# Two attention and feed-forward layers on eight cores: the order of TensorE's work changed in five stages

## The chip, the cores and the metric

One Trainium2 chip with eight cores. Every core runs the same program on its own 4 of the 32 batches; the cores exchange nothing. The metric is the device time in microseconds of the slowest core, lower is better. TensorE does the matrix products (PE in the profile, PEld its weight loads), VectorE (DVE), ScalarE (ACT) and GpSimd (POOL) do the rest, and the SP queue issues all transfers.

## What is computed

Four blocks in a row, each added to its input `x` (batch, 128 tokens, 128 features):

```python
x = x + xattn(layernorm(x), ctx, L0)        # 16 heads of 64, 77 context rows of 96
x = x + moe(layernorm(x), L0)               # 16 experts, 4 chosen in 2 of 4 groups, relu squared, 2 shared units
x = x + xattn(layernorm(x), ctx, L1)
x = x + attention_then_dense_moe(layernorm(x), L1)

def xattn(x, c):  q, k, v = x @ Wq, c @ Wk, c @ Wv; return softmax(q k^T / 8) v @ Wo + bo
def moe(x):       w = router(x @ gate.T); return sum_e w[e] * relu(x @ up[e].T)**2 @ down[e].T + shared
def attention_then_dense_moe(x):
    x = x + softmax((x Wq + bq)(x Wk + bk)^T / sqrt(128)) (x Wv + bv) Wo + bo
    g = softmax(x @ Wg + bg);  return x + sum_e g[e] * (relu(x W1[e] + b1[e]) W2[e] + b2[e])
```

All inputs and outputs are float32. A product that needs more than one pass is done as three products of a high part and a low part (`split3`): high by high, high by low, low by high. So most tensors exist twice, `_h` (a rounded copy, made by ACT) and `_l` (what is left, made by DVE or POOL).

## The kernel before, in words

Each engine has its own list of instructions, written out by hand; the engines wait on semaphores only. There is no planner: the order of the calls in the functions of an engine's block is its queue. The eight banks of PSUM are given out by hand as well (`bank(b, ...)`, `KEYS_AT`, `WQ_BANK`, `TOK_BANK`, `WO_BANK`, `BANK1`), and a product that writes a bank waits for the copy that last read it.

*An attention* (`L` is 0 or 1) first multiplies the query and key weights of each head (`fused`, for the first attention `fused_pair`, which takes the two heads of a chunk in turns, each on 64 of the 128 rows). With the context these give eight key blocks (`keys`, copied to `kp_h` by ACT and `kp_l` by DVE). Eight items follow (a batch and half of its heads; item `j` of pair `j // 4`). In slot `k`, TensorE does the transposes of item `k - 2`'s weights (`weights_T`), the scores of item `k`, and the weighted values of item `k - 2` (`attended`); DVE does sums and reciprocal of item `k - 1`, then maxima of item `k` and the subtraction; ACT the exponentials and the copies; POOL scales the weights (`normed`, 308 columns twice). `values` are products that fill in: those with `ahead` stand behind the scores, the others at the slot's end (`x0_fill`, `x1_fill`). `projected(L, b)` is the output product of a batch.

*The first feed-forward* (`f0`) transposes the normalised tokens, makes the router's logits, ten up products (`f0_up`), the weight of each expert for each token (the router, a chain of small DVE operations, ends in `cw`), its transposes (`f0_weight_T`) and their copy `cwT`, spreads these over the hidden units (`f0_spread`), and does ten down products. ACT or POOL squares the hidden units (`SQ_ON_POOL`), DVE multiplies them by the spread weights (`weighted`, from chunk 2 on), ACT rounds them (`f0_hi`), DVE or POOL makes the low part (`low`, `f0_low`). The second attention's fused products, its first key blocks and values are put in between.

*The second feed-forward* (`f1`) begins inside the second attention's last slots: tokens, queries and keys, scores and softmax of the first pair of batches, then 32 up and 32 down products in the order of the list in `f1`; the second pair's attention is put between the first of them. Weight pieces are rounded by ACT (`w_hi`) and their low parts made by POOL or DVE (`w_lo`) as they come into `raw`.

`warm`, `keep_clock` and `keep_f1_clock` are products whose result nobody reads.

## Time and profile before

| | us |
|---|---|
| median of 3 runs (lowest, highest) | 203.54 (202.86, 221.4) |
| profiled execution | 203.95 |
| its span, slowest core (fastest core) | 202.1 (200.8) |
| TensorE busy | 191.8 |
| DVE busy | 153.2 |
| ACT busy | 131.7 |
| POOL busy | 74.2 |

The profiled execution's time is the span of its slowest core and 1.85 us around it. Busy time counts the union of an engine's records; a matmul's record reaches beyond the point at which the next one starts, so waits of TensorE are better read from starts than from gaps. The stages of the profiled core: first attention's items from 18.9, first feed-forward from 65, second attention's items from 101.5, second feed-forward's up products from 143.9, the end at 202.1.

### The profile page before, as it was taken

The numbers are of one execution on the slowest core, as the hardware profiler recorded it, in microseconds if no ns is written. First come the engines' busy times: TensorE is split into PE (matmuls) and PEld (weight loads), VectorE is DVE, ScalarE is ACT, GpSimd is POOL, SyncE is SP. The second block draws the span as 40 slices with busy tenths as digits, with TensorE's granted clock in tenths as the row PEclk, the third lists the DMA queues.
The fourth block names the chain that finished last, engine by engine and source line by source line (L and its number), as shares of the span: only waits on it lengthen the run. The fifth ranks groups of instructions, "written<-read, shape, count | busy, mean of one in ns | idle before, by whom it ended". The sixth has DMA issues, their size and how long they took to land.

```text
span 202.1 us, 3863 instructions; the slowest of 8 cores (200.8 to 202.1 us)
## 1 busy us (share of the span) xinstructions
PE 191.8 (95%) x1372; PEld 156.5 (77%) x1372; DVE 153.2 (76%) x325; ACT 131.7 (65%) x254; POOL 74.2 (37%) x95
## 2 busy tenths in 40 slices
PE   7798999999999998999999999999999999999994
PEld 2476867789989895665876889888898979887773
DVE  0177898687784899887788786774587888999984
ACT  2157787665570679684758886566399789966630
POOL 0010285255240103544409977585200015432220
PEclk9999999999999999999999999999999999999998
DMA  5987585000023000000033302303403008200001
GB/s 86 228 191 179 111 230 152 0 2 5 0 104 107 0 3 0 0 0 2 9 74 110 101 28 81 103 6 104 107 0 100 10 8 214 94 0 2 0 0 52
DMA packets 16565, 13.15 MB, mean 65 GB/s; under 512 B 3625, under 2 KB 14451, under 8 KB 16419
## 3 DMA queue, kind: packets, MB, share of 16 engines
q1 hardware_dynamic: 16547, 12.91, 24.5%
q8 instruction: 11, 0.18, 0.4%
q14 instruction: 7, 0.06, 0.1%
HBM read 12.63 MB, written 0.28 MB: 64 GB/s over the span
## 4 chain that ended last, share of the span: by engine, by line
PE 71%; DVE 12%; ACT 7%; DMA 3%; issue 2%; POOL 1%; SPq 1%; DVEq 0%
PE banks L80 15%; PE banks L81 12%; PE banks L82 12%; PE banks L590 7%; PE banks L560 7%; PE banks L540 6%; DMA ctx_raw<-in_ctx 3%; PE banks L484 2%; DVE kp_l L1532 1%; PE banks L651 1%; ACT x_prob L1123 1%; DVE x_prob L1482 1%; DVE f_w_l L1698 1%; DVE x_mx L1475 1%; ACT kp_h L1114 1%
## 5 line engine op out<-in xcount | busy, mean ns | idle before, releaser
L1921 POOL TENSOR_TENSOR x_prob<-x_prob,x_ri 128x308 f32<-128x308 f32 x32 | 21.7, 699 | 27.7 <-DVE x_ri L1490 27.6
L1341 ACT ACTIVATE f_h<-banks,f_cols 128x256 f32<-128x256 f32 (+1 forms) x48 | 24.5, 547 | 6.6 <-PE banks L82 5.4
L1777 DVE TENSOR_TENSOR f_hl<-f_h,f_hh 128x512 fp32r<-128x512 f32 x32 | 22.7, 721 | 2.7 <-ACT f_hh L1348 2.1
L2006 POOL TENSOR_TENSOR f_acc<-f_acc,f_part 128x256 f32<-128x256 f32 (+1 forms) x10 | 11.4, 1138 | 34.8 <-ACT f_acc L1394 19.1
L80 PE MATMUL banks<-f_hh,f_w_h 128*128 128x256 f32 (+1 forms) x58 | 20.5, 353 | 1.0 <-POOL f_hl L1953 0.4
L1129 ACT COPY x_pT<-banks 77x512 f32<-77x512 f32 x32 | 17.2, 581 | 6.6 <-PE banks L540 6.4
L80 PE MATMUL banks<-xh,f_w_h 128*128 128x256 f32 (+1 forms) x58 | 20.3, 351 | 0.6 <-ACT f_h L1207 0.4
L81 PE MATMUL banks<-xl,f_w_h 128*128 128x256 f32 (+1 forms) x58 | 19.3, 333 | 0.0
L81 PE MATMUL banks<-f_hl,f_w_h 128*128 128x256 f32 (+1 forms) x58 | 19.3, 332 | 0.0
L82 PE MATMUL banks<-f_hh,f_w_l 128*128 128x256 f32 (+1 forms) x58 | 19.2, 331 | 0.0
L82 PE MATMUL banks<-xh,f_w_l 128*128 128x256 f32 (+1 forms) x58 | 19.2, 331 | 0.0
L540 PE MATMUL banks<-ident,x_prob 128*77 128x128 f32 x128 | 18.0, 277 | 0.5 <-POOL x_prob L1921 0.5
L560 PE MATMUL banks<-x_pT,v 77*64 77x128 f32 x256 | 17.5, 279 | 0.4 <-ACT x_pT L1129 0.4
L540 PEld LDWEIGHTS banks<-ident,x_prob 128*77 128x77 f32 x128 | 14.4, 147 | 3.7 <-POOL x_prob L1921 3.4
L560 PEld LDWEIGHTS banks<-x_pT,v 77*64 77x64 f32 x256 | 13.6, 136 | 4.1 <-ACT x_pT L1129 1.9
L590 PE MATMUL banks<-wo,x_oT 128*128 128x128 f32 x128 | 16.5, 280 | 0.0
L1488 DVE TENSOR_REDUCE x_rs<-x_prob 128x8 f32<-128x616 f32 x16 | 12.6, 789 | 4.8 <-ACT x_prob L1123 4.7
L590 PEld LDWEIGHTS banks<-wo,x_oT 128*128 128x128 f32 x128 | 15.1, 192 | 1.0 <-issue 1.0
L80 PEld LDWEIGHTS banks<-f_hh,f_w_h 128*128 128x128 f32 x58 | 10.9, 188 | 6.2 <-issue 2.0
L1475 DVE TENSOR_REDUCE x_mx<-banks 128x8 f32<-128x616 f32 x16 | 12.5, 781 | 2.7 <-PE banks L82 2.7
L1123 ACT ACTIVATE x_prob<-x_prob 128x616 f32<-128x616 f32 x16 | 11.5, 719 | 4.5 <-DVE x_prob L1482 4.2
L1532 DVE TENSOR_TENSOR kp_l<-banks,kp_h 128x616 fp32r<-128x616 f32 x16 | 12.6, 789 | 2.4 <-ACT kp_h L1114 2.3
(235 smaller groups left out, 489.6 us busy)
## 6 DMA issues: line engine op xcount, KB each, us to landing
raw<-in_L_ffn_W SPq DMA_DIRECT2D x8, 512.0 KB, 4.7
wo<-in_L_xattn_Wo SPq DMA_DIRECT2D x2, 512.0 KB, 8.6
f_gb<-gates_by_expert SPq DMA_DIRECT2D x2, 512.0 KB, 5.8
f_gb<-gates_by_expert SPq DMA_DIRECT2D x1, 1024.0 KB, 8.9
raw<-in_L_xattn_Wv SPq DMA_DIRECT2D x2, 384.0 KB, 6.2
raw<-in_L_xattn_Wq SPq DMA_DIRECT2D x2, 256.0 KB, 6.4
f_h<-in_L_ffn_up_w SPq DMA_DIRECT2D x1, 512.0 KB, 10.4
f_h<-in_L_ffn_down_w SPq DMA_DIRECT2D x1, 512.0 KB, 7.5
```

What stands on the lines that cost most here:

```text
L80: pe.matmul(out, a_hi, b_hi, start=first, stop=False)
L81: pe.matmul(out, a_hi, b_lo, start=False, stop=False)
L82: return pe.matmul(out, a_lo, b_hi, start=False, stop=last)
L540: last = T.transpose(bank(4 + odd, NK, P, m * P), prob[:, j % 3, HALF * odd + m], ident[:])
L560: last = T.matmul(ps[DH * odd:DH * (odd + 1), at:at + P], v[:, b, h * DH:(h + 1) * DH], pT[:, j % 2, HALF * odd + m], start=True, stop=True)
L590: last = T.matmul(bank(WO_BANK[b], P, P), oT[:, c, b % PAIR], wo[L][:, c * P:(c + 1) * P], start=c == 0, stop=c == NCH - 1)
L1129: S_.copy(pT[:, j % 2, HALF * odd:HALF * (odd + 1)].rearrange("k m t -> k (m t)"), bank(4 + odd, NK, BANK)).then_inc(X[L]["t_sb"], 1)
L1341: last = S_.activation(h1[:, s % RING1, hs], bank(s % 2, P, hs.stop - hs.start, hs.start), ACT.Relu, bias=cols[:, c:c + 1])
L1475: x_steps[L].link(V.tensor_reduce(mx[:, j % 2].rearrange("p (o m) -> p o m", o=2), sim_ps(j), AX_X, ALU.max))
L1532: V.tensor_tensor(pair_sb(kp_l, p), pair_ps(b), pair_sb(kp_h, p).bitcast(F32), ALU.subtract).then_inc(K["kp_lo"], 1)
L1777: V.tensor_tensor(hl1[:, b], h1[:, b], hh1[:, b].bitcast(F32), ALU.subtract).then_inc(M["h_lo"], 1)
L1921: G.tensor_tensor(prob[:, j % 3, hs], prob[:, j % 3, hs], ri[:, j % 2, hs].unsqueeze(2).broadcast_to([P, HALF, NK]), ALU.mult).then_inc(X[ ...
```

## The change

Seven groups of edits; no arithmetic is added or taken away but fillers.

1. Start: the first tokens' transposes go to bank 2 and wait for key block 0 alone; key block 3 goes to bank 0.
2. First attention: values 5 and 7 move from the end of slots 3 and 4 to slots 4 and 5, between `weights_T` and `scores`; ACT's copies move with them.
3. The second attention's four `fused` runs become two `fused_pair` runs; two fillers stand ahead of the logits.
4. Router: DVE normalises the second pair first and starts the router without a key block's low half ahead of it; key blocks 1 to 3 come one up product later.
5. Way out of the first feed-forward: the transposes of the router's weights go ahead of values 2, and DVE's first `low` goes behind their copy.
6. Second attention: values 6 and 7 ahead of key block 7, whose low half goes behind item 1's maxima; in slot 6 output product 1 goes ahead of `attended`, and ACT's exponentials ahead of its copy; all `attended` copies on ACT.
7. Second feed-forward: tokens, queries, keys and scores of the first pair one step earlier, values later; six fillers become one; up 2 and 3 ahead of the second pair's tokens and queries, down 0 behind up 3, up 7 ahead of down 4.

The diff, cut to its core:

```diff
-KEYS_AT = (2, 0, 4, 2, 4, 6, 4, 0)
+KEYS_AT = (2, 0, 4, 0, 4, 6, 4, 0)
-TOK_BANK = ((0, 7), (6, 7))
+TOK_BANK = ((2, 7), (6, 7))
-KEYS1_BANK = (5, 2, 5, 2, 0, 4, 2, 4)
+KEYS1_BANK = (5, 2, 5, 2, 0, 4, 2, 0)
 def attended_on_act(L, j):
-    return j < 2 if L == 0 else j != ITEMS - 2
+    return L == 1 or j < 2
...
             def slot(L, k, fill):          # TensorE
                 if 2 <= k < ITEMS + 2:
                     weights_T(L, k - 2)
+                if L == 0 and k in (4, 5):
+                    if k == 4:
+                        pe.wait_ge(X[0]["xnT_lo"], NPAIR)
+                    values_of(0, k - 1, False)
                 if k < ITEMS:
                     scores(L, k)
                 fill(k, True)
...
+                if (L, k) == (1, 6):
+                    projected(1, 1)
                 if 2 <= k < ITEMS + 2:
                     attended(L, k - 2)
...
                 if k == 9:
-                    fused(1, 0, 0)
+                    fused_pair(1, 0, 0)
...
                 else:                       # keys_behind(7)
-                    pe.wait_ge(K["kp_lo"], 8 + 6)
+                    pe.wait_ge(X[1]["sub"], 1)
                 keys(1, p, KEYS1_BANK[p])
             def f0():
                 f0_tokens_T(0)
-                fused(1, 1, 1)
-                fused(1, 2, 2)
+                fused_pair(1, 1, 2)
                 keys_ahead(0)
                 f0_tokens_T(1)
-                fused(1, 3, 3)
+                pe.wait_ge(F["xT_sb"], 1)
+                keep_clock(2, 4)
                 f0_logits()
                 for i in range(CF - 1):
                     f0_up(i)
-                    if i < 3:
-                        keys_ahead(i + 1)
+                    if 0 < i < 4:
+                        keys_ahead(i)
...
-                pe.wait_ge(F["relu"], CF - 1)
-                values(1, 2, values_bank(1, 2))
                 f0_weight_T()
                 f0_up(CF - 1)
                 f0_spread(CS)
                 f0_spread(CS + 1)
+                pe.wait_ge(F["relu"], CF - 1)
+                values(1, 2, values_bank(1, 2))
...
             def f1_start():
                 weights_T(1, ITEMS - 1)
-                f1_scores(0)
-                attended(1, ITEMS - 1)
+                f1_v(0)
                 projected(1, 2, (1,))
                 f1_weights_T(0)
+                attended(1, ITEMS - 1)
+                f1_attended(0)
                 projected(1, 3, (0,))
-                f1_attended(0)
+                f1_hidden_T(0)
                 projected(1, 3, (1,))
-                f1_hidden_T(0)
-                keep_f1_clock(6)
+                keep_f1_clock(1)
...
                 f1_up(1)                    # f1, TensorE
+                f1_up(2)
                 f1_tokens_T(1)
-                f1_up(2)
+                f1_up(3)
+                f1_down(0)
                 f1_qk(1)
-                f1_down(0)
                 f1_v(1)
-                f1_up(3)
...
+                f1_up(7)
                 f1_down(4)
-                f1_up(7)
...
+            pe.wait_ge(K["kp_lo"], 1)       # TensorE's start
+            tokens_T(0, 0)
             pe.wait_ge(K["kp_lo"], 2)
-            tokens_T(0, 0)
             keys(0, 3, KEYS_AT[3])
...
             def f0():                       # DVE
                 fused_lo(1, 0, 0)
+                normalise(1, 1)
                 f0_tokens_lo(0)
-                normalise(1, 1)
                 fused_lo(1, 1, 1)
+                f0_tokens_lo(1)
                 fused_lo(1, 2, 2)
-                f0_tokens_lo(1)
                 fused_lo(1, 3, 3)
...
-                next_keys()
                 router(next_keys)
-                low(0)
                 dve.wait_ge(F["cwT_psum"], 1)
                 V.tensor_copy(cwT[:], bank(7, LOW + NE, TOK)).then_inc(F["cwT_sb"], 1)
+                low(0)
                 low(1)
...
-                if (L, k) == (1, 1):        # DVE, slot
-                    keys_lo(1, 7, KEYS1_BANK[7])
+                if (L, k) == (1, 7):
+                    normalise(3, 0)
                 if k < ITEMS:
                     maxima(L, k)
                     below_maxima(L, k)
```

On ACT the copies follow their products: in slot 1 of the second attention both weight copies behind the exponentials, the first feed-forward weight piece ahead of values 6, and in slot 8 the tokens, queries and exponentials of the second feed-forward's first pair ahead of `attended(6)`; weight piece 7 is rounded in `f1_start` instead of slot 8. The bank of output product 3 of the second attention becomes 4.

## Rows read from the trace of the kernel before

**Rows 1.** The page: busy times, TensorE's clock in slices, chain by engine.
```profile
PE 191.8 (95%) x1372; PEld 156.5 (77%) x1372; DVE 153.2 (76%) x325; ACT 131.7 (65%) x254; POOL 74.2 (37%) x95
...
PEclk9999999999999999999999999999999999999998
...
PE 71%; DVE 12%; ACT 7%; DMA 3%; issue 2%; POOL 1%; SPq 1%; DVEq 0%
```

**Rows 2.** Stretches: start:end, length, busy us of each engine, clock, DMA.
```profile
200.90:202.10 1.20, 0.00 (x0) 0.00 (x0) 0.00 (x0) 0.00 (x0) 0.00 (x0) 0.50 0.31 93
```

**Rows 3.** Chain that ended last, 12 to 20 us: start, us, what.
```profile
15.14 0.72 DVE kp_l L1532
...
15.90 0.44 PE banks L444 x2
```

**Rows 4.** Timeline of TensorE, slot 4: start, us, line, out<-in, count.
```profile
37.12 0.30 PE L82 MATMUL banks<-kp_h,xl 128*128 128x308 f32 x1
37.52 0.46 PE L80 MATMUL banks<-wv_h,cT_h 96*77 96x512 f32 x1
```

**Rows 5.** Timeline of TensorE, fused products of both attentions.
```profile
17.12 1.12 PE L471 MATMUL banks<-x_wqT,x_wkT 64*96 64x128 f32 x16
...
64.81 1.11 PE L484 MATMUL banks<-x_wqT,x_wkT 64*96 64x128 f32 x8
...
66.22 1.63 PE L484 MATMUL banks<-x_wqT,x_wkT 64*96 64x128 f32 x16
```

**Rows 6.** Timeline of DVE, router and way out.
```profile
70.81 0.69 DVE L1528 TENSOR_TENSOR fused_l<-banks,fused_h 96x512 fp32r<-96x512 f32 x1 [0.49 <-ACT fused_h L1110]
...
81.89 0.23 DVE L1646 TENSOR_TENSOR x_oT<-f_cw,x_oT 128x64 fp32r<-128x64 f32 x1
82.63 1.14 DVE L1667 TENSOR_TENSOR f_hl<-f_h,f_hh 128x512 fp32r<-128x512 f32 x1 [0.52 <-ACT f_hh L1215]
84.02 0.69 DVE L1673 CAST f_cwT<-banks 80x512 fp32r<-80x512 f32 x1 [0.24 <-PE banks L729]
84.63 0.68 DVE L1667 TENSOR_TENSOR f_hl<-f_h,f_hh 128x512 fp32r<-128x512 f32 x1
85.30 1.28 DVE L1679 TENSOR_TENSOR f_h<-f_h,banks 128x512 f32<-128x512 f32 x2
```

**Rows 7.** Timeline of POOL, squares of the way out.
```profile
82.19 1.04 POOL L1959 TENSOR_TENSOR x_prob<-x_prob 128x512 f32<-128x512 f32 x1 [3.45 <-DVE x_oT L1646]
83.19 1.49 POOL L1959 TENSOR_TENSOR x_oT<-x_oT 128x512 f32<-128x512 f32 x1
```

**Rows 8.** Timeline of DVE beside POOL's sums, 165 to 170 us.
```profile
165.67 0.43 DVE L1775 CAST f_hh<-f_h 128x512 fp32r<-128x512 f32 x1
...
169.36 0.96 DVE L1775 CAST f_hh<-f_h 128x512 fp32r<-128x512 f32 x1
```

**Rows 9.** Timeline of POOL, second attention's first slots.
```profile
109.07 1.27 POOL L1914 TENSOR_TENSOR f_w_l<-raw,f_w_h 128x512 fp32r<-128x512 f32 x1
```

**Rows 10.** Timeline of POOL, scaling of item 6.
```profile
130.15 1.35 POOL L1921 TENSOR_TENSOR x_prob<-x_prob,x_ri 128x308 f32<-128x308 f32 x2
```

**Rows 11.** Timeline of DVE, maxima of item 7 and normalisation.
```profile
129.96 0.75 DVE L1475 TENSOR_REDUCE x_mx<-banks 128x8 f32<-128x616 f32 x1
...
131.46 0.60 DVE L1455 TENSOR_SCALAR xn<-x,mv,rstd 128x128 f32<-128x128 f32 x2
```

**Rows 12.** DMA issues: KB each, median us to landing.
```profile
raw<-in_L_ffn_W SPq DMA_DIRECT2D x8, 512.0 KB, 4.7
```

**Rows 13.** Timeline of TensorE, second feed-forward's start.
```profile
142.32 1.62 PE L1004 MATMUL banks<-f_w_h 128*128 128x512 f32 x6
...
149.91 0.61 PE L900 MATMUL banks<-f_kT,f_qT 128*128 128x128 f32 x4
...
162.21 0.38 PE L932 MATMUL banks<-ident,f_gates 128*8 128x128 f32 x2
```

**Rows 14.** Timeline of TensorE, the wait for the context.
```profile
9.05 0.47 PE L435 MATMUL banks<-ident,ctx_raw 77*96 77x77 f32 x4 [1.17 <-DMA ctx_raw<-in_ctx]
```

More of the change, by code:

```diff
@@ L337, in network, with wo_ps @@
         WO_SLOTS = {5: (0,), 6: (1,), 9: (2, 3)}
+        def wo_ps(L, b):
+            return bank(4, P, P) if (L, b) == (1, 3) else bank(WO_BANK[b], P, P)
         def pair_ps(b):
@@ L474, in fused_pair @@
                             last.then_inc(K["f_psum"], 1)
-            def fused(L, q, b):
-                half, odd = q // 2, q % 2
-                r = slice(DH * odd, DH * (odd + 1))
-                pe.wait_ge(K["wqT_sb"], 2 * L + half + 1)
-                pe.wait_ge(K["wkT_sb"], 2 * L + half + 1)
-                for i in range(HALF):
-                    m = HALF * half + i
-                    last = T.matmul(bank(b, CD, P, i * P), wkT[r, m * CD:(m + 1) * CD], wqT[r, m * P:(m + 1) * P], start=True, stop=True)
-                last.then_inc(K["f_psum"], 1)
             def keys(L, p, b):
@@ L588, in projected_half, with projected_part @@
             def projected_half(L, b, half):
-                for c in range(HALF * half, HALF * (half + 1)):
-                    last = T.matmul(bank(WO_BANK[b], P, P), oT[:, c, b % PAIR], wo[L][:, c * P:(c + 1) * P], start=c == 0, stop=c == NCH - 1)
-                if half == 1:
+                projected_part(L, b, HALF * half, HALF * (half + 1))
+            def projected_part(L, b, c0, c1):
+                for c in range(c0, c1):
+                    last = T.matmul(wo_ps(L, b), oT[:, c, b % PAIR], wo[L][:, c * P:(c + 1) * P], start=c == 0, stop=c == NCH - 1)
+                if c1 == NCH:
                     last.then_inc(X[L]["wo_psum"], 1)
@@ L662, in x0_fill @@
                     tokens_T(0, 1)
-                if k == 3 and not ahead:
-                    pe.wait_ge(X[0]["xnT_lo"], NPAIR)
-                values_of(0, k, ahead)
+                if ahead or k < 3:
+                    values_of(0, k, ahead)
                 if ahead:
@@ L1138, in slot @@
                     weights_T(L, k - 2)
+                if L == 0 and k in (4, 5):
+                    values(0, VALUES[0][k - 1, False], 7)
                 before_exp(k)
@@ L1179, in x0_after @@
                     keys(0, 5, KEYS_AT[5])
-                if k > 2 and (k, False) in VALUES[0]:
-                    values(0, VALUES[0][k, False], 7)
                 if k in WT_BEHIND:
```

95 lines of the change are left out of this document (50 added, 45 removed).

## Prediction

> **What bounds the kernel now.** I read the page's head first. TensorE is busy for 95% of the span, but only 71% of the chain that ended last is TensorE's; the rest is DVE (12%), ACT (7%) and others [rows 1]. A busy matmul record reaches past the start of the next one, so the 95% hides waits. I therefore read TensorE's timeline by the starts of its instructions: where the next one starts later than its kind normally lets it, TensorE's queue waited. The reader will find three kinds of stretch. From about 165 us on products follow each other without a wait, so an earlier arrival there is kept in full. In the first attention's slots 3 to 5 and at the start TensorE waits a little for ACT and DVE. In the first feed-forward's router and way out, in the second attention's first slots and around the second feed-forward's first 20 us, DVE, POOL and ACT set the pace and TensorE has slack. An edit that only frees TensorE is worth something in the first two kinds alone.
>
> The granted clock stands at its upper level in every slice but the last [rows 1]; there 200.9 to 202.1, behind the last product, shows 0.50, that is 1.2 instead of 2.4 GHz [rows 2].
>
> The profiled execution took 203.95 us: the 202.1 us span of its slowest core and 1.85 around it. This is 0.4 above the median of 203.54. I work in differences on the profiled core and take them off the median.
>
> **Start.** The transposes of the first tokens wait for the second key block's low half, because both use bank 0: low half done at 15.86, transposes at 15.90, key block 3 only after them [rows 3]. In bank 2 they need the first block's low half and the tokens alone, both there by 15.14, so they run while block 3 waits for 15.86. Block 3 and all behind it come earlier by the transposes' issue, 0.2 us (bounds 0.1 and 0.25; the 0.44 of the row includes the drain).
>
> **First attention, slots 3 to 5.** Values 5 and 7 stood at the tail of slots 3 and 4, after which weights_T came; now they stand between weights_T and scores. The value product is the same; what changes is that weights_T starts some 0.7 us earlier, so ACT's copies of the transposed weights are earlier too. Today values 6 starts at 37.52 though the last score product was issued at 37.12 and takes 0.14 to issue: 0.26 of waiting for those copies [rows 4]. It goes. ACT then copies in the order weights, value 5, value 6, exponentials; the exponentials still come about 0.2 earlier than today, so nothing new is late. Two products are moved so; I take twice the 0.26, 0.5, bounds 0.3 and 0.8. From slot 5 on TensorE's queue has no such waits, so this is kept up to the router.
>
> **Fused products of the second attention.** Four runs of 8 records (1.11, 1.63 for two, 1.11) become two runs of 16, and the first attention's run of 16 takes 1.12 [rows 5]: the two row halves run side by side. That takes 1.6 us off TensorE; two fillers add about 0.6 (0.26 each, worked out further down, and a switch). But the next thing is DVE: the fused low halves, the tokens' low halves and the router are one DVE queue. Its only gap that goes is the 0.49 ahead of the last fused low half at 70.81 [rows 6]. The key block's low half that preceded the router now stands in it; its place costs nothing, its 0.8 stays. The later keys_ahead wait for those low halves, which delays two up products queued behind them on TensorE and the relus on ACT that wait for these; the last relus end about 0.5 earlier than today all the same. So the combine weights cw, today finished at 82.12 [rows 6], come 0.4 earlier (bounds 0 and 0.6), at about 81.7; the 1.0 us of TensorE is slack.
>
> **Way out of the first feed-forward.** Values 2 no longer stands ahead of the transposes of cw, so cw's copy on DVE starts at about 82.7 instead of 84.02. Then DVE does low(0) and low(1), 0.68 each, and the first weighted hidden, today at 85.30 [rows 6]. If nothing else happens that is 82.7 + 0.61 + 2 x 0.67 = 84.65 by the starts of these rows, 0.65 earlier. But low(0), done today in DVE's idle time before cw's copy, moves behind it, and there POOL squares. Rows: low(0) took 1.14 while POOL squared from 82.19 to 83.23, and ended 0.55 after that; POOL's next square took 1.49 instead of 1.04 and ended 0.9 after low(0); low(1), with POOL idle, took 0.68 [rows 6, 7]. The same with a cast: 0.43 alone, 0.96 beside POOL's sums [rows 8]. So these operations exclude each other. After the change squares 7, 8 and 9 follow cw: 81.8 to 82.8, to 83.9, and 9, whose up product now comes 1.2 earlier, stands ready. Low(0) waits for 83.9 and ends at 84.45; square 9 gets in and ends at 85.4; low(1) ends at 85.95. The first weighted hidden is then at 85.95, 0.65 late, and the round trip weighted, ACT's rounding, POOL's low halves passes most of it on. Which of two waiting engines gets in second is open; I take -0.3, bounds -0.8 and +0.7.
>
> The Trainium skill, page "SBUF — State Buffer", section "Who interferes with whom", says it as a rule: a VectorE instruction with two SBUF inputs and a GpSimd instruction that reads SBUF exclude each other for the whole instruction. These rows agree with it. By this rule this stage loses what its reordering wins; by a reading in which engines only share time it would win 0.65.
>
> **Second attention, first slots.** Key block 7 goes behind values 6 and 7 and its low half behind the maxima of item 1: DVE's 0.8 leaves the path to item 1's exponentials, which come some 0.4 earlier. On TensorE the block now waits until item 0's scores are read (104.3), with the scores of item 1 queued behind it; they come at 105.2, as today within 0.1, since they wait for key block 6's low half anyway. But scores of item 2 write bank 0 and wait for that low half, to about 108.7, and the gain meets POOL, which works without a gap up to 110.34 (normalising, then a weight's low half) before it can scale item 1 [rows 9]. The transposes of item 1 stay where they are; item 2's exponentials come behind a later copy. I take -0.1, bounds -0.3 and +0.4.
>
> **End of the second attention and its hand-over.** Projection 1 ahead of attended 4 brings batch 1 about 1.1 earlier, hence moments, rstd and the normalisation, which leaves 131.46 for about 129.1. There POOL starts to scale item 6, today at 130.15 [rows 10], at the same moment; if the two exclude each other as above, maxima 7 starts at 130.9 instead of 129.75 (today 129.96) [rows 11]. Transposing the tokens, queries, keys and their scores move ahead of the last weights, at the price of one TensorE wait of about 0.7 for the queries' copy. Weight piece 7's rounding on ACT comes about 3.5 later, and with it the next load into its part of raw on SP's queue; that lands in 4.7 [rows 12] and is not read before 165, so it is hidden by some 20. Attended 6 moves from DVE to ACT, behind the second feed-forward's exponentials; the output product of batch 2 waits for it, which is in the times below. Five of six fillers go: 1.62 with drain for six, so 0.26 each, 1.3 in all [rows 13]. The first up product, today right behind them at 143.9, comes at 142.4, or at 143.1 with the collision.
>
> **Second feed-forward.** Up 2 and 3 ahead of the second pair's tokens and queries: TensorE waits 0.7 for ACT's copy of queries 1, which stands behind two relus; the second pair's scores come at 149.1, today 149.91. Up 7 ahead of down 4 fills the wait there for a weight's low half. By the transposes of the second gates, today 162.21 [rows 13], DVE's queue decides, at 161.5 without and 162.15 with the collision. So of 1.5 us at the first up product 0.05 to 0.7 is left: I take 0.4, bounds -0.3 and +0.9.
>
> **Sum.** 0.2 + 0.5 - 0.3 - 0.1 + 0.4 = 0.7; 203.54 - 0.7 = 202.8 us.
>
> **Rivals.** (a) TensorE's own queue decides more than I say, and the exclusions don't bite in the new order: 0.25 + 0.7 + 0.7 + 0.2 + 0.9 = 2.75, so 200.8. For it: 95% busy; against: the chain's 71% [rows 1]. With the saved 1.6 and 1.3 of TensorE counted in full, 3.6 in all, 199.9. (b) Slower: POOL and DVE exclude each other at the way out and at the normalisation both. 0.2 + 0.3 - 0.8 - 0.3 - 0.1 = -0.7, so 204.2. It decides from a first weighted hidden about 0.8 later than today's. For it: rows 6 to 8; against: one of the collisions hangs on a tenth of a microsecond. (c) The clock falls in the new TensorE waits, since five fillers are gone: some 7 us of products between 135 and 143 at half speed add 3 to 7, so 207 to 210. Against: the wait of 1.17 for the context [rows 14] lies in slices at the upper level [rows 1], and none of the new ones is longer. (d) The values' move does nothing, the wait of slots 3 and 4 turning up elsewhere: 203.3.
>
> The Trainium skill, page "TensorE: Matmul & The Clock Gate", section "What's actually happening", has an idle TensorE's clock throttled and activity releasing it; that speaks against dropping fillers. No row but the last of the run shows it at work.
>
> **How the numbers follow.** Forecast, 202.2 to 203.3: 0.45. (d): 0.08. (a): 0.25, of which 0.07 below 199.5. (b): 0.18. (c): 0.04. The range takes (a)'s first time, 0.3 less for its second, and (b): 200.5 to 204.2. Two per cent, about what a measurement of this kernel can tell from no change, is 4.1 us: faster 0.07, slower 0.04, within 0.89.
>
> **What would show it.** The distance from the context's transposes to scores 0 shorter by 0.2; projection 0 by another 0.5; no wait ahead of values 6. On the way out I am right if low(0) and low(1) take above 1.0 us each beside POOL's squares, and cw's copy is early; wrong if both take 0.68. At the hand-over I am right if the two normalisations, 0.60 together today [rows 11], take over 1.0. Wrong altogether if TensorE's clock shows anything but 1.00 before the last product, or if a wait that I have at nothing, the scores of item 2 or ACT's queue with attended 6, ends last.

## The result, and the profile after

The changed kernel takes 201.77 us (median of 8 runs, 201.44 to 203.91), the one before 203.32 (8 runs of the same session). The ratio is 0.9923, 95% interval 0.9898 to 0.9948: 1.6 us faster, with 1.1 to 2.1 in the interval. The ratio leaves out one slow run of the kernel before, at 221.4 us. The forecast was 202.8, a gain of 0.7. The measured time lies inside the range of 200.5 to 204.2, but below the 202.2 to 203.3 that had the largest chance, and the gain is more than twice the forecast.

The page of the changed kernel, against [rows 1]: busy shares and the chain hardly move, and the clock stays at its upper level in every slice, with five fillers fewer at the hand-over (and two more ahead of the logits).

```profile
PE 189.5 (95%) x1369; PEld 154.7 (78%) x1369; DVE 153.3 (77%) x324; ACT 131.7 (66%) x255; POOL 75.4 (38%) x95
...
PEclk9999999999999999999999999999999999999999
...
PE 70%; DVE 13%; ACT 9%; issue 3%; DMA 3%; POOL 1%; SPq 0%; ACTq 0%; DVEq 0%
```

The profiled executions, 203.95 and 201.44 us, differ by more than the change: the context came at 9.05 us on the core shown before [rows 14], at 8.03 on the one shown now. So I compare distances between starts on TensorE. First the marks of the changed kernel (core 0), then those of the kernel before (core 1), columns as in [rows 4]: context's transposes, scores 0, output product 0 of the first attention, logits, transposes of cw, third spread, transposes of the way out, scores 0 of the second attention, first up product, second gates' transposes. (Before, the context is in [rows 14] and the gates in [rows 13].)

```profile
8.03 0.43 PE L439 MATMUL banks<-ident,ctx_raw 77*96 77x77 f32 x4
...
17.91 0.38 PE L80 MATMUL banks<-kp_h,xh 128*128 128x308 f32 x1 [0.64 <-DVE kp_l L1538]
...
42.05 0.49 PE L586 MATMUL banks<-wo,x_oT 128*128 128x128 f32 x2
...
67.67 0.40 PE L714 MATMUL banks<-f_gate,xT 128*128 128x16 f32 x2
...
80.64 0.38 PE L731 MATMUL banks<-ident,x_oT 128*80 128x128 f32 x2
...
85.36 0.40 PE L743 MATMUL banks<-f_cwT,f_pairs 80*128 80x512 f32 x1
...
94.69 0.38 PE L763 MATMUL banks<-ident,f_yT 128*128 128x128 f32 x2
...
99.48 0.38 PE L80 MATMUL banks<-kp_h,xh 128*128 128x308 f32 x1
...
140.60 0.36 PE L80 MATMUL banks<-xh,f_w_h 128*128 128x256 f32 x1
...
159.61 0.38 PE L935 MATMUL banks<-ident,f_gates 128*8 128x128 f32 x2
```

```profile
18.88 0.38 PE L80 MATMUL banks<-kp_h,xh 128*128 128x308 f32 x1 [0.65 <-DVE kp_l L1532]
...
43.62 0.49 PE L590 MATMUL banks<-wo,x_oT 128*128 128x128 f32 x2
...
70.09 0.40 PE L712 MATMUL banks<-f_gate,xT 128*128 128x16 f32 x2
...
83.38 0.38 PE L729 MATMUL banks<-ident,x_oT 128*80 128x128 f32 x2
...
87.41 0.40 PE L741 MATMUL banks<-f_cwT,f_pairs 80*128 80x512 f32 x1
...
96.74 0.38 PE L761 MATMUL banks<-ident,f_yT 128*128 128x128 f32 x2
...
101.53 0.38 PE L80 MATMUL banks<-kp_h,xh 128*128 128x308 f32 x1
...
143.89 0.36 PE L80 MATMUL banks<-xh,f_w_h 128*128 128x256 f32 x1
```

These distances are rigid: the eight cores of a run agree within 0.1 us. Two have two levels, scores 0 (9.83 or 10.05 behind the context before, with one core at 9.98; 9.66 or 9.88 after) and the transposes of item 1 (after: 9.66 or 9.82 behind scores 0), from which the first up product takes over the levels. What picks the level is not shown. Medians over the eight cores, us:

| stretch | before | after | gain | forecast |
|---|---|---|---|---|
| context to scores 0, level by level | 9.83, 10.05 | 9.66, 9.88 | 0.17 | 0.2 |
| scores 0 to output product 0 | 24.73 | 24.15 | 0.58 | 0.5 |
| output product 0 to way out | 53.12 | 52.64 | 0.48 | -0.3 |
| 2nd scores 0 to transposes of item 1 | 9.53 | 9.81 | -0.28 | -0.1 |
| transposes of item 1 to second gates | 51.13 | 50.33 | 0.80 | 0.4 |
| second gates to the output sums | 35.74 | 35.77 | -0.03 | 0 |

The sum is 1.72, of which the runs measure 1.6. Two terms make the difference: the way out, 0.78 better than forecast, and the hand-over with the second feed-forward, 0.40 better.

**Way out.** Timeline of the changed kernel, core 0, DVE and POOL, answering [rows 6, 7]: cw's last operation, square 7, the copy of cw, square 8, low 0 and 1 in one line, two weighted hiddens, low 2.

```profile
79.99 0.23 DVE L1652 TENSOR_TENSOR x_oT<-f_cw,x_oT 128x64 fp32r<-128x64 f32 x1
...
80.30 1.04 POOL L1964 TENSOR_TENSOR x_prob<-x_prob 128x512 f32<-128x512 f32 x1 [4.25 <-DVE x_oT L1652]
...
81.28 0.69 DVE L1677 CAST f_cwT<-banks 80x512 fp32r<-80x512 f32 x1 [1.06 <-PE banks L731]
81.30 2.77 POOL L1964 TENSOR_TENSOR x_oT<-x_oT 128x512 f32<-128x512 f32 x1
...
81.88 1.28 DVE L1673 TENSOR_TENSOR f_hl<-f_h,f_hh 128x512 fp32r<-128x512 f32 x2
...
83.08 1.27 DVE L1684 TENSOR_TENSOR f_h<-f_h,banks 128x512 f32<-128x512 f32 x2
84.45 1.16 DVE L1673 TENSOR_TENSOR f_hl<-f_h,f_hh 128x512 fp32r<-128x512 f32 x1
```

The exclusion is there, but it falls on the other engine: low 0 and 1 run at full speed, and POOL's square 8, issued 0.02 us after the copy started, takes 2.77 instead of 1.04. Nothing waits for it directly, since its own hidden is weighted last but one. Square 9 behind it comes later and meets low 2, which takes 1.16 where it took 0.69 before; the weighted hidden behind low 2 waits another 0.19 for its spread, so that costs nothing either.

**Hand-over.** The same view at the second attention's end, answering [rows 10, 11], with TensorE's attended 5 and the transposes behind it:

```profile
127.16 1.36 POOL L1926 TENSOR_TENSOR x_prob<-x_prob,x_ri 128x308 f32<-128x308 f32 x2
127.23 1.37 DVE L1461 TENSOR_SCALAR xn<-x,mv,rstd 128x128 f32<-128x128 f32 x2 [0.18 <-POOL rstd L1899]
...
127.84 1.09 PE L553 MATMUL banks<-x_pT,v 77*64 77x128 f32 x16
...
128.86 0.44 PE L870 MATMUL banks<-ident,xn 128*128 128x128 f32 x2
```

The two normalisations take 1.37 where they took 0.60. They end at 128.60; attended 5 holds TensorE until 128.86.

**First slots of the second attention.** The chain of waits, as in [rows 3]: key block 7's low half is now what scores 2 waits for. The prediction foresaw that wait and put -0.1 on these slots.

```profile
105.91 0.72 DVE kp_l L1538
106.63 0.40 issue
107.03 0.38 PE banks L80
```

**First attention, slot 4.** Values 6 start with the issue of the last score product; the wait of [rows 4] is gone.

```profile
36.07 0.30 PE L82 MATMUL banks<-kp_h,xl 128*128 128x308 f32 x1
36.21 0.39 PE L80 MATMUL banks<-wv_h,cT_h 96*77 96x512 f32 x1
```

### The profile page after: what moved, and what is told of

The parts are those of the page before. It is cut to its first block, busy times and chain, and to the rows that moved or that the text cites. A ratio compares the mean times of both kernels' runs of the same rounds, so it can differ in the third digit from the quotient of the medians.

```text
span 199.6 us, 3856 instructions; the slowest of 8 cores (198.1 to 199.6 us)
## 1 busy us (share of the span) xinstructions
PE 189.5 (95%) x1369; PEld 154.7 (78%) x1369; DVE 153.3 (77%) x324; ACT 131.7 (66%) x255; POOL 75.4 (38%) x95
## 4 chain that ended last, share of the span: by engine, by line
PE 70%; DVE 13%; ACT 9%; issue 3%; DMA 3%; POOL 1%; SPq 0%; ACTq 0%; DVEq 0%
PE banks L80 14%; PE banks L82 12%; PE banks L81 12%; PE banks L553 8%; PE banks L586 7%; PE banks L533 6%; DMA raw<-in_L_xattn_Wq 3%; DVE kp_l L1538 2%; PE banks L475 2%; DVE f_hl L1782 1%; PE banks L654 1%; ACT kp_h L1118 1%; PE banks L463 1%; ACT x_pT L1133 1%; DVE f_w_l L1703 1%
## 5 line engine op out<-in xcount | busy, mean ns | idle before, releaser
L1118 ACT CAST kp_h<-banks 128x616 fp32r<-128x616 f32 x16 | 10.8, 676 | 5.6 <-PE banks L82 5.5
```

Source lines behind the costliest of these rows:

```text
L1118: S_.copy(pair_sb(kp_h, p), pair_ps(b)).then_inc(K["kp_hi"], 1)
```

## The experiments

Each is the changed kernel with one edit or one group of edits. One execution's time moves with the context's arrival (6.5 to 9.2 us on single cores), so they are compared by the same distances, medians over eight cores (P0 is output product 0, S0 the second attention's scores 0, U0 the first up product). "Time" is one run, with the kernel before on the same chip beside it, and decides nothing alone; b_best has 6 runs.

| run | S0 to P0 (first) | P0 to logits | logits to cw's transposes | those to third spread | P0 to way out | S0 to item 1 | S0 to U0 | U0 to gates | time (before) |
|---|---|---|---|---|---|---|---|---|---|
| before | 24.73 | 26.47 | 13.30 | 4.03 | 53.12 | 9.53 | 42.35 | 18.31 | 203.32 |
| changed | 24.15 | 25.63 | 12.96 | 4.72 | 52.64 | 9.81 | 41.13 | 19.01 | 201.77 |
| w_values2 | 24.15 | 25.63 | 13.65 | 4.24 | 52.84 | 9.66 | 40.98 | 19.01 | 201.47 (202.84) |
| w_low0 | 24.16 | 25.63 | 12.96 | 5.23 | 53.15 | 9.83 | 41.14 | 19.01 | 201.79 (202.84) |
| w_pool_first | 24.16 | 25.63 | 12.96 | 5.49 | 53.41 | 9.75 | 41.06 | 19.02 | 203.66 (202.84) |
| r_fused4 | 24.15 | 26.49 | 12.96 | 4.71 | 53.49 | 9.66 | 40.98 | 19.02 | 202.36 (202.84) |
| s_ramp | 24.15 | 25.63 | 12.96 | 4.72 | 52.63 | 9.52 | 40.85 | 19.01 | 201.44 (202.98) |
| h_fill6 | 24.15 | 25.63 | 12.96 | 4.72 | 52.63 | 9.81 | 42.29 | 18.94 | 202.76 (202.98) |
| h_order | 24.15 | 25.63 | 12.96 | 4.72 | 52.63 | 9.81 | 41.13 | 19.23 | 201.36 (202.98) |
| l_undo | 24.74 | 25.62 | 12.96 | 4.71 | 52.62 | 9.82 | 41.13 | 19.02 | 201.62 (202.98) |
| b_way | 24.16 | 25.63 | 12.97 | 3.54 | 52.50 | 9.83 | 41.15 | 19.03 | 201.52 (203.67) |
| b_swap | 24.15 | 25.63 | 12.97 | 4.71 | 52.61 | 9.82 | 41.13 | 19.00 | 201.90 (203.67) |
| h_alone | 24.16 | 25.63 | 12.97 | 4.71 | 52.63 | 9.83 | 41.06 | 19.01 | 201.94 (204.54) |
| b_best | 24.15 | 25.63 | 12.96 | 3.54 | 52.36 | 9.53 | 40.85 | 18.50 | 200.70 (203.40) |

### Values 2 back ahead of cw's transposes (w_values2)

```diff
+                pe.wait_ge(F["relu"], CF - 1)
+                values(1, 2, values_bank(1, 2))
                 f0_weight_T()
                 f0_up(CF - 1)
                 f0_spread(CS)
                 f0_spread(CS + 1)
-                pe.wait_ge(F["relu"], CF - 1)
-                values(1, 2, values_bank(1, 2))
```

> The changed kernel with values 2 of the second attention back ahead of the transposes of the router's weights on TensorE; DVE's order stays new. Distances are from output product 0 of the first attention; in the changed kernel the transposes stand at 38.6, the third spread at 43.3, the transposes of the way out at 52.6 us (before: 39.8, 43.8, 53.1). Theory A (TensorE's own queue ends last from its up products to the third spread, which has no wait in it): the transposes come 0.7 later, at 39.3, and the third spread and the way out do not move by more than 0.1. Theory B (the new place of values 2 is what wins): the way out comes 0.5 to 0.7 later, at 53.1 to 53.3. Theory C, the prediction's (low halves lose against POOL's squares): the copy of the weights now comes behind square 8, so low 0 takes over 1.0 us and the way out comes 0.4 to 0.7 later.

The transposes come 0.69 later, the third spread 0.19, the way out 0.20. This lies between theory A (0.1 at most) and theory B (0.5 to 0.7): most of the 0.69 is taken up before the third spread, and the product's new place is worth 0.2. Theory C misses: all three low halves take 0.68 to 0.69, since square 8 is over before the copy has ended. The first weighted hidden is back at 41.73 from output product 0 (before 41.67, changed kernel 41.04), and yet the way out keeps 0.28 of its 0.48: that hidden does not decide alone.

### Low 0 back ahead of the copy (w_low0)

```diff
+                low(0)
                 dve.wait_ge(F["cwT_psum"], 1)
                 V.tensor_copy(cwT[:], bank(7, LOW + NE, TOK)).then_inc(F["cwT_sb"], 1)
-                low(0)
                 low(1)
```

> The changed kernel with DVE's low 0 back ahead of the copy of the router's weights. Theory A: low 0 stands beside square 7 and takes 1.1 us, the copy comes 0.6 to 0.7 later, and everything behind the first spreads on TensorE with it: third spread at 43.9 to 44.0 us, way out at 53.2 to 53.3. Rival (DVE has slack here, TensorE alone decides): no move, 43.3 and 52.6. Theory C, the prediction's: the old place is the better one, since low 0 then meets one square only: the way out 0.3 or more earlier, at 52.3.

Core 0, low 0, squares 8 and 9 in one line, copy, low 1:

```profile
79.76 1.32 DVE L1673 TENSOR_TENSOR f_hl<-f_h,f_hh 128x512 fp32r<-128x512 f32 x1 [0.35 <-ACT f_hh L1219]
80.49 2.93 POOL L1964 TENSOR_TENSOR x_oT<-x_oT 128x512 f32<-128x512 f32 x2
81.00 0.68 DVE L1678 CAST f_cwT<-banks 80x512 fp32r<-80x512 f32 x1
81.60 0.92 DVE L1673 TENSOR_TENSOR f_hl<-f_h,f_hh 128x512 fp32r<-128x512 f32 x1
```

Theory A, a little smaller than its 0.6 to 0.7: low 0 waits for square 7 (79.49 to 80.53), the copy and with it the way out come 0.51 later. So moving low 0 behind the copy, which the prediction charged with a loss, wins half a us.

### POOL's square 8 forced ahead of low 0 (w_pool_first)

```diff
                 V.tensor_copy(cwT[:], bank(7, LOW + NE, TOK)).then_inc(F["cwT_sb"], 1)
+                dve.wait_ge(F["sq_pool"], 4)
                 low(0)
                 low(1)
```

> The changed kernel with low 0 on DVE made to wait until POOL's square 8 has ended: the order that the prediction had taken for granted. In the changed kernel square 8 is issued 0.02 us behind the copy of the router's weights and takes 2.76 us instead of 1.04. If the copy does not keep POOL out, square 8 takes 1.04 and low 0 ends 0.5 us later than now; if it does, square 8 ends 1.7 after its issue and low 0 1.1 later. Low 1 or square 9 comes next: with square 9 first low 1 ends about 2 us later than now, otherwise as late as low 0. The first weighted hidden, now 41.0 from output product 0, is then at 41.5 to 43.0, and the way out at 53.1 to 54.0 (theory A with the price of the collision). If the way out stays at 52.6, DVE's order did not decide in this stage at all.

Core 0, copy, square 8, low 0 and 1 in one line, square 9:

```profile
80.64 0.69 DVE L1677 CAST f_cwT<-banks 80x512 fp32r<-80x512 f32 x1 [1.04 <-PE banks L731]
80.68 1.04 POOL L1965 TENSOR_TENSOR x_oT<-x_oT 128x512 f32<-128x512 f32 x1
...
81.75 2.14 DVE L1673 TENSOR_TENSOR f_hl<-f_h,f_hh 128x512 fp32r<-128x512 f32 x2 [0.43 <-POOL x_oT L1965]
82.01 1.33 POOL L1965 TENSOR_TENSOR x_oT<-x_oT 128x512 f32<-128x512 f32 x1 [0.30 <-ACT x_oT L1211]
```

The copy does not keep POOL out: square 8 takes 1.04 beside it. Low 1 then loses to square 9; the first weighted hidden stands at 42.39, 0.7 later than before the change, and the way out at 53.41, 0.3 later than before. This is the prediction's case, and its price: 0.65 and 0.3 were forecast. The mechanism was sized rightly; what did not happen was POOL coming first.

### The fused products in four runs (r_fused4)

```diff
-                    fused_pair(1, 0, 0)
+                    fused(1, 0, 0)
...
-                fused_pair(1, 1, 2)
+                fused(1, 1, 1)
+                fused(1, 2, 2)
+                fused(1, 3, 3)
```

> The changed kernel with the second attention's fused products as four runs of 8 again; all else stays new. TensorE has 1.6 us more to do ahead of the logits. Theory A (TensorE's queue decides up to the transposes of the router's weights): logits 1.0 to 1.6 later than now (25.6 from output product 0), transposes of the router's weights 0.9 to 1.6 later, way out 0.9 to 1.6 later. The prediction's theory (the 1.6 us on TensorE are slack, DVE's queue decides): combine weights at most 0.4 later, way out at most 0.4 later.

Logits 0.86 later, the way out 0.85. Theory A has the better of it, though its lowest figures were 1.0 and 0.9; the prediction's 0.4 is out. cw is finished at 39.03 from output product 0, against 38.17 in the changed kernel and 38.49 before: the pairs win 0.86 there, and the rest of the edits up to there loses 0.5 of it (by difference; that part was not run alone).

One core of this run is an accident worth an experiment. On core 1 square 8 was issued at the very start of the copy, and the other order came about by itself (core 1, copy, square 8, low 0 and 1):

```profile
81.90 0.69 DVE L1690 CAST f_cwT<-banks 80x512 fp32r<-80x512 f32 x1 [1.08 <-PE banks L742]
81.90 1.04 POOL L1977 TENSOR_TENSOR x_oT<-x_oT 128x512 f32<-128x512 f32 x1
82.51 2.43 DVE L1686 TENSOR_TENSOR f_hl<-f_h,f_hh 128x512 fp32r<-128x512 f32 x2
```

Its third spread stands 0.57 later than on the other seven. Eight traces have DVE's order of the changed kernel: its own, r_fused4, s_ramp, h_fill6, h_order, l_undo, b_swap and h_alone, 64 cores. Square 8 was issued 0.000, 0.008 and 0.009 us behind the copy's start on three cores (this one, two of h_fill6) and took 1.04; on the other 61 it was issued 0.011 to 0.046 behind it and took 2.74 to 2.78.

### The second attention's first slots as before (s_ramp)

```diff
                 if k == 0 and ahead:
+                    keys_behind(7)
                     pe.wait_ge(X[1]["xnT_lo"], 1)
                     values(1, 6, values_bank(1, 6))
                     values(1, 7, values_bank(1, 7))
-                    keys_behind(7)
...
                 if (L, k) == (1, 1):            # ACT
-                    weights_T(1, 0)
+                    weights_T(1, 0, (1,))       # its first half ahead of the exponentials
...
+                if (L, k) == (1, 1):            # DVE, ahead of the maxima of item 1
+                    keys_lo(1, 7, KEYS1_BANK[7])
```

(with the bank and the waits of before, and ACT's copies of key block 7 and values 6 and 7 in the order of before)

> The changed kernel with the second attention's first slots as they were (key block 7 ahead of values 6 and 7, its low half ahead of the maxima of item 1, the first copy of item 0's transposed weights ahead of item 1's exponentials). From the second attention's scores 0 the transposes of item 1 stand at 9.7 to 9.8 us now (before 9.5), the first up product of the second feed-forward at 41.1. Theory A (scores of item 2 wait for key block 7's low half in the new order, and that sets the slots behind it): transposes of item 1 at 9.5, up product and all behind it 0.1 to 0.3 earlier. Rival (the new order wins 0.4 at item 1's exponentials, as its edit suggests): 0.1 to 0.4 later. Rival (POOL decides, nothing else): no move.

Item 1's transposes at 9.52 on every core, as before, and the up product 0.28 earlier by the medians: theory A. The new order costs 0.13 or 0.29, by level, and the rest of the change carries it.

### Six fillers again (h_fill6)

```diff
-                keep_f1_clock(1)
+                keep_f1_clock(6)
```

> The changed kernel with six fillers ahead of the second feed-forward again, in place of one: 1.3 us more of TensorE at a place where its queue runs without a wait. The first up product is 1.3 later. Theory A (TensorE's queue decides there, DVE's only at the second gates): the second gates' transposes, now 60.1 from scores 0, are 0.4 to 0.9 later, as 0.7 of the gain at the first up product are given back up to them now. Rival (DVE's queue decides by the second gates, so fillers are free): 0.1 later or less. Rival (TensorE decides all along): 1.3 later.

The up product is 1.16 later, the gates 1.09: the third theory, that nearly all is passed on. DVE's queue (core 0) shows one way in which it is passed on: its second feed-forward begins with the gates' maxima, which wait for logits behind the first up product, so the rest of the queue starts later with it.

```profile
142.32 0.17 DVE L1755 TENSOR_TENSOR f_gates<-banks,f_bg 128x16 f32<-128x16 f32 x1 [1.36 <-PE banks L929]
```

### The second feed-forward's list as before (h_order)

```diff
                 f1_up(1)
-                f1_up(2)
                 f1_tokens_T(1)
-                f1_up(3)
-                f1_down(0)
+                f1_up(2)
                 f1_qk(1)
+                f1_down(0)
                 f1_v(1)
+                f1_up(3)
                 f1_scores(1)
```

(with down 4 ahead of up 7, and ACT's and DVE's lists of before)

> The changed kernel with the second feed-forward's list as before on TensorE, ACT and DVE (up 2 and 3 not ahead of the second pair's tokens and queries, down 4 ahead of up 7); the hand-over in front of it stays new. From the first up product to the second gates' transposes the changed kernel takes 19.0 us, the one before 18.3. Theory A (the list is worth something only because DVE's queue is late there): 19.0 to 19.5, so the end 0 to 0.5 later. Rival (the new list costs the 0.7): 18.3, end 0.7 earlier.

19.23 instead of 19.01: theory A, at 0.22. So the old list does not win back the 0.70 that are given back between the first up product and the gates: without the fillers it has a wait of its own (core 0).

```profile
141.09 0.71 POOL L1899 TENSOR_TENSOR rstd<-var_eps,minus_half 128x2 f32<-128x2 f32 x1
141.83 0.60 DVE L1461 TENSOR_SCALAR xn<-x,mv,rstd 128x128 f32<-128x128 f32 x2 [1.09 <-POOL rstd L1899]
...
142.49 0.44 PE L870 MATMUL banks<-ident,xn 128*128 128x128 f32 x2 [0.71 <-DVE xn L1461]
```

The second pair's tokens go through POOL's rstd and DVE's normalisation behind output product 3. Before, six fillers covered that; here TensorE waits 0.71 for it, and in the changed kernel up 2 fills the wait. The changed kernel has its wait further on: the queries stand behind up 3 and down 0, and the scores, 6.62 behind the first up product, before 6.02 [rows 13], wait for ACT's copy of the keys (core 0):

```profile
147.22 0.71 PE L903 MATMUL banks<-f_kT,f_qT 128*128 128x128 f32 x4 [0.48 <-ACT f_kT L1312]
```

Either edit alone lengthens the stretch from the first up product to the gates, beside the 18.31 of before: the new list by 0.63 with six fillers left in (h_fill6), the missing fillers by 0.92 with the old list (this run), and both together by 0.70. The hand-over ahead of it is the new one in all three; with it, old list and six fillers together were not run.

### Values 5 and 7 back at the ends of their slots (l_undo)

```diff
-                if L == 0 and k in (4, 5):
-                    if k == 4:
-                        pe.wait_ge(X[0]["xnT_lo"], NPAIR)
-                    values_of(0, k - 1, False)
...
+                if k == 3 and not ahead:
+                    pe.wait_ge(X[0]["xnT_lo"], NPAIR)
+                values_of(0, k, ahead)
```

(ACT's copies likewise)

> The changed kernel with values 5 and 7 of the first attention back at the end of slots 3 and 4. From scores 0 to output product 0 the changed kernel takes 24.15 us, the one before 24.73. If the move is worth what the prediction says, 24.6 to 24.8, and all behind it as much later; if the start or the next stage gave it, 24.15.

24.74, as before the change, and nothing else moves: the move is worth 0.59 by itself.

### The two normalisations kept apart from POOL (h_alone)

```diff
                     rstds(3, 0)
+                    pool.wait_ge(LN["xn"], 3 * NB + PAIR)
                 normed(1, k - 1)
                 if k == 1:
                     normalise(2, 1)
-                if k == 7:
-                    pool.wait_ge(LN["xn"], 3 * NB + PAIR)
```

> The changed kernel with POOL's scaling of item 6 made to wait for DVE's two normalisations of the second feed-forward's first pair, so that the two do not meet. Now they take 0.71 and 0.73 us beside POOL's scaling (0.34 and 0.33 before), and the transposes of these tokens on TensorE start at 29.4 us from scores 0, when attended 5 has ended. The prediction's theory (the meeting costs 0.7 at the first up product, now 41.1): normalisations 0.35 each, first up product up to 0.7 earlier, less what the scaling of item 6, 0.7 later, takes back. Theory A (the meeting lies beside TensorE's attended 5 and costs nothing): tokens' transposes at 29.4 as now, transposes of item 6's weights 0 to 0.3 later, first up product 0 to 0.3 later.

Core 1, where the second attention's scores 0 stand at 99.14, 0.34 earlier than in the view above:

```profile
126.91 0.60 DVE L1461 TENSOR_SCALAR xn<-x,mv,rstd 128x128 f32<-128x128 f32 x2 [0.19 <-POOL rstd L1899]
...
127.59 1.36 POOL L1926 TENSOR_TENSOR x_prob<-x_prob,x_ri 128x308 f32<-128x308 f32 x2 [0.72 <-DVE xn L1461]
...
128.53 0.44 PE L870 MATMUL banks<-ident,xn 128*128 128x128 f32 x2
```

0.60 for the pair, as before the change, and the transposes stand at 29.39 from scores 0, in the changed kernel at 29.38: they do not come earlier. The queries behind them do, at 30.79 instead of 31.09, but the scores after those then wait 0.35 for ACT's copy, and of the 0.30 the first up product keeps 0.07. POOL's later scaling takes nothing back: the transposes of item 6's weights stand at 29.66 in both. The meeting is real and costs 0.07 where it stands.

### Values 2 and 3 later, no square beside a low half (b_way)

```diff
-SQ_ON_POOL = (1, 3, CF - 3, CF - 2, CF - 1)
+SQ_ON_POOL = (1, 3, CF - 3, CF - 2)
...
+                    if i == CS + 3:
+                        pe.wait_ge(F["relu"], CF - 1)
+                        values(1, 2, values_bank(1, 2))
+                    if i == CS + 5:
+                        pe.wait_ge(F["relu"], CF)
+                        values(1, 3, values_bank(1, 3))
...
+                f0_square(CF - 1)                    # ACT
...
+                if i == CF - 2:                      # POOL, square 8
+                    pool.wait_ge(F["h_lo_dve"], 2)
```

> The changed kernel with three edits on the way out of the first feed-forward: values 2 and 3 go behind the fourth and the sixth spread on TensorE (their copies on ACT behind the same chunks), square 9 goes from POOL to ACT behind relu 9, and POOL's square 8 waits until DVE's low 1 has ended, so that it never meets a low half. Theory A (TensorE's queue decides up to the third spread, and 1.4 us of it are values 2 and 3): the third spread 0.7 to 1.4 earlier after the transposes of the router's weights (now 4.7), the way out 0.4 to 0.7 earlier, as far as DVE's first weighted hidden leaves slack; low 2 takes 0.7 instead of 1.16. Rival (DVE's low halves and weighted hiddens decide): way out 0 to 0.2 earlier. Rival (ACT's new square and the late values press on the last slots): later.

The third spread comes 1.18 earlier, the way out 0.14: the rival. TensorE's queue set the third spread; behind it something else limits at once, most likely the round trips of DVE, ACT and POOL, which this run does not take apart. There the two engines meet again, now POOL's low 3 and DVE's low 4 (core 0; 0.90 instead of 0.69):

```profile
85.28 1.29 POOL L1960 TENSOR_TENSOR f_hl<-f_h,f_hh 128x512 fp32r<-128x512 f32 x1 [1.21 <-ACT f_hh L1220]
...
86.22 0.90 DVE L1675 TENSOR_TENSOR f_hl<-f_h,f_hh 128x512 fp32r<-128x512 f32 x1
```

### Queries and keys of the second pair ahead of down 0 (b_swap)

```diff
-                f1_down(0)
                 f1_qk(1)
+                f1_down(0)
                 f1_v(1)
                 f1_scores(1)
```

> The changed kernel with TensorE's queries and keys of the second pair ahead of down 0 instead of behind it. Now the values product of that pair ends at 5.9 us from the first up product and the scores start at 6.6, waiting for ACT's two copies of queries and keys. Theory A (TensorE's queue decides in the second feed-forward's first 20 us, so a wait filled is kept): scores 0.5 to 0.7 earlier, second gates' transposes 0.3 to 0.7 earlier, end as much. Rival, the prediction's (DVE's queue decides by the second gates): scores earlier, gates within 0.1 of now, at 19.0.

Scores at 6.17 from the up product instead of 6.62, gates unmoved: the prediction's view, DVE decides next. Core 0: the first gates' transposes wait for DVE's gates, which stand behind the values.

```profile
147.29 0.17 DVE L1766 TENSOR_TENSOR f_gates<-f_gates,f_ginv 128x16 f32<-128x16 f32 x1
...
147.51 0.38 PE L935 MATMUL banks<-ident,f_gates 128*8 128x128 f32 x2 [0.52 <-DVE f_gates L1766]
```

### What the runs pointed to, together (b_best)

s_ramp and b_swap, b_way with values 3 behind the last spread, and

```diff
-                f1_values(1)                # DVE
                 f1_gates(0)
+                f1_values(1)
```

> The changed kernel with what the runs so far point to: the second attention's first slots as before (as in s_ramp); POOL's square 8 kept behind DVE's low 1 and square 9 on ACT; values 2 behind the fourth spread and values 3 behind the last one on TensorE, their copies on ACT behind chunks 4 and 8; the second pair's queries and keys ahead of down 0, and DVE's first gates ahead of its values. Theory A2 (from the third spread on DVE's weighted hiddens set the way out, and one of them waited for a spread behind values 3; DVE's gates set the second feed-forward): way out 0.4 to 0.7 earlier than the changed kernel, transposes of item 1 0.1 to 0.3 earlier, second gates' transposes 0.3 to 0.6 earlier; in all 0.8 to 1.6 us, 200.2 to 201.0 beside 201.8. Rival (something else of the two stages is next at once): only the 0.1 to 0.3 of the slots and 0.1 of the way out, 201.3 to 201.6.

200.70 us (200.24 to 201.16), ratio to the kernel before 0.9853, 95% interval 0.9814 to 0.9892: the fastest of those run. By the distances it wins 0.28 on the way out, 0.28 in the slots and 0.51 at the second gates against the changed kernel, 1.07 in all: theory A2, though the way out fell short of its 0.4. Swapping the products alone gave nothing, with DVE's gates moved too it gave 0.51: two queues were late at the same point. So 0.51 of the 0.70 that the changed kernel gives back here is the order of these two lists.

## Why the prediction was right and where it was wrong

**Start, first attention.** Right: 0.17 for 0.2 (read from the traces, not run alone), 0.58 for 0.5, and l_undo gives the latter to the moved values alone. Rival (d) is out.

**Fused products and router.** cw is 0.32 earlier where 0.4 was forecast, and the last relu ahead of cw's transposes, which ends at 80.04 against 82.10, is 0.49 earlier after output product 0, where "about 0.5" was. Wrong was the sentence that the 1.0 us of TensorE is slack, and with it the opening claim that freeing TensorE alone is worth nothing in the router and on the way out: undoing the pairs costs 0.86 at cw and 0.85 at the way out.

**Way out, the step that failed:** "Low(0) waits for 83.9 and ends at 84.45; square 9 gets in [...]. The first weighted hidden is then at 85.95, 0.65 late". By the prediction's own sign ("wrong if both take 0.68") it missed: low 0 and low 1 take 1.28 together. The first weighted hidden came 0.63 early, at 41.04 from output product 0 instead of 41.67, and the stage ended 0.48 earlier instead of 0.3 later. The exclusion itself was read rightly from rows 6 to 8, and w_pool_first shows its price in the forecast order. But the prediction said which engine came second was open and then took the losing case for DVE. In fact square 8 arrived 0.01 to 0.05 us after DVE's copy had started with low 0 next behind it, and POOL, whose square nobody waited for directly, stood still for 1.7 us. That the time still fell into the range is no merit of this step: the range had been drawn to take in rival (a).

The Trainium skill, page "SBUF — State Buffer", section "Who interferes with whom", says that issue order decides who blocks. Read by the starts in the trace it would put POOL first, as the forecast did: square 8 starts at 81.30, low 0 at 81.88. It fits the 64 cores only if low 0 counts as issued when the copy ahead of it starts: DVE first from 0.011 us on, POOL first up to 0.009. On that reading the first weighted hidden would have been forecast 0.65 early, the prediction's case in which nothing else happens.

**Second attention's first slots.** Right in mechanism and within its bounds, but not in price: scores 2 wait for key block 7's low half, which ends at 106.63, or 108.68 on the clock of the kernel before (scores 0 2.05 later), for a forecast of 108.7. The cost is 0.13 or 0.29, not 0.1. The prediction had named the scores of item 2, if that wait ended last, as a sign of being "wrong altogether"; it does stand in the chain that ended last, at this small price.

**Hand-over.** Its gain at the first up product, with the slots' 0.28 taken out, is 1.22 + 0.28 = 1.50, the 1.5 of the forecast's case without the collision. The collision came, 1.37 for two normalisations as foretold, and its price of 0.7 did not: h_alone takes the collision away and gains 0.07. So the mis-sized term is the forecast's +0.4, which measured 0.80. The prediction took the middle between 0.7 without the price and 0.05 with it; the collision lies beside TensorE's own attended 5, and the case without the price came, within 0.1.

**Second feed-forward.** Right: from an up product at 142.4 the prediction had the second pair's scores at 149.1, 6.7 behind it, held by ACT's copy, and the second gates at 161.5, 19.1 behind it. They came 6.62 and 19.01 behind it, so the loss of 0.70 on this stretch was foreseen. The order of the new lists makes up 0.51 of it, as b_best shows; the other 0.19 is open. That DVE's queue decides by the gates holds in b_swap, once the scores come earlier. Yet DVE's queue starts with the first up product, so what is won there is mostly kept (h_fill6: 1.09 of 1.16).

**Rivals.** (a) had the right sign at the way out, but its 2.75 needed 0.9 from the hand-over and no loss in the slots; the measured 1.6 lies between it and the forecast. (b)'s mechanism can be had by force, at +0.77 on the way out, and by chance, at +0.57 on the third spread. (c): no slice leaves the upper level.

Still open: what in the router's edits loses the 0.5 at cw; why the three edits undone singly on this stretch (the pairs 0.85, low 0 0.51, values 2 0.20) come to 1.56 and the whole to 0.48, of which that 0.5 explains only a part; and whether the start's 0.17 would show alone.

## What to carry to other kernels

When two engines exclude each other, price both orders and ask for each who waits for the loser; the cost is that of the loser's dependants. Here it was nothing for POOL's square 8, 0.07 for the two normalisations, and 0.77 at the way out with the first order turned round. Where the order hangs on hundredths of a microsecond, fix it with a wait, as b_best does (what that wait is worth by itself was not run). A saved wait is kept only as far as the next queue that is late at the same point, so move both queues' instructions together.

## What was not expected of the hardware

An operation of DVE that is next in its queue and has nothing to wait for behaves as if it claimed its place when the one ahead of it starts, not when it starts itself: low 0 started 0.58 us after square 8 was issued (81.88 and 81.30) and still went first, with the edge between 0.009 and 0.011 us behind the copy's start (three cores on one side of it, 61 on the other). It is not that square 8 was under way and then slowed: it ended at 84.07, 0.91 behind low 1, so no more than 0.13 of its 1.04 was done by the time low 1 ended. A low half that waited for a square saves as much: low 0 before the change ended 0.54 behind square 7, of its 0.68 [rows 6, 7]. Nor does the copy itself keep POOL out: where low 0 was held by a wait for square 8 (w_pool_first), square 8 was issued as late, 0.011 to 0.037 behind the copy's start, and took 1.04 beside it. Back-to-back low halves then kept POOL out through both of them, 2.77 us for a square of 1.04. That the place is claimed at that moment is inferred from these times; no run shows the mechanism itself.
